# Rolled chunk loops and other steps for three of ScalarE's operations in a bidirectional Mamba block with a gated FFN

## The chip, the cores and the metric

The kernel runs on one core of a Trainium2 chip. The metric is the device time of one launch in microseconds (us); the median of three runs is 5121.57 us. Engines are called as the profile calls them: PE is TensorE, DVE is VectorE, ACT is ScalarE, POOL is GpSimd, SP is SyncE, which issues DMAs here.

## What is computed

The input x is 2 x 4096 x 256. A layer norm with a modulation of its own per batch goes into two Mamba layers, one of which reads the sequence backwards; the mean of their sigmoids is normalised and added back with a gain. A second modulated norm and a ternary-weight FFN follow.

```
h = layernorm(x) * (1 + ca) + sa
# _mamba(h), once forwards, once on the reversed sequence:
xi, z = split(h @ in_proj.T);  xi = silu(causal_conv4(xi) + conv_b)
dt, B, C = split(xi @ x_proj.T);  dt = softplus(dt @ dt_w.T + dt_b)
h_t = exp(dt_t * A) * h_(t-1) + (dt_t * xi_t) * B_t        # 512 channels x 16 states
y_t = sum over states(h_t * C_t) + xi * D;  y = (y * silu(z)) @ out_proj.T
d = layernorm(0.5 * (sigmoid(y_f) + sigmoid(y_b))) * ln_g + ln_b + h
x = x + ga * d
h = layernorm(x) * (1 + cb) + sb
x = x + gb * w3(gelu(h2(gelu(h1(silu(w1(h)) * w2(h))))))   # 256 -> 1024 -> 1024 -> 1024 -> 256
```

## The kernel before

There are three stages: a setup, the Mamba stage, and the FFN. In each one, every engine has its own instruction stream in an order that is written out by hand, and semaphores tie the streams together.

The sequence is cut into 8 chunks of 512 tokens, with two batches, so 16 chunks make a pass. The Mamba stage has two passes: the first runs backwards over the sequence, the second forwards and joins both. So there are 32 chunks, and each engine's program is a `body(ch)` for each of them between a prologue and a flush. `schedule` calls the body; before the change it does so 32 times, with constants. The FFN has its own `schedule` of 16 bodies.

Within a chunk, the state is worked off in 32 units k: a state index for two of the four groups of 128 channels. A unit has two scans, so 64 steps number the work of a chunk, 0 to 63. For each step ACT computes a decay, exp(dt * A), into one of three PSUM banks (`decay`, L925; `SLOT` says which bank, and step 63 takes bank 1, as step 61 does), and DVE scans with it (`scan`, L1180). POOL multiplies the scans' other input (`weigh_b`, L1030), up to four units ahead. Four units later the state is multiplied by C: in 26 units by DVE (`weigh_c`, L1189), with C spread over the partitions by PE (L695), in 6 by POOL (L1041). PE turns and sums the result in PSUM (L713) and adds the skip term (L725). ACT copies y out (`evacuate`, L881) at the steps of `EVAC = (43, 11)`, the second half of a chunk at step 11 of the next chunk.

Besides this, the engines do for the next chunk what stands before its scans, and for the last one what stands behind them. The tables at the head of the file say at which step. Those that matter here are of ACT: `AT_XI` for the Silu of the convolved input (L844), `AT_ZS` for the Silu of the gate z (`z_silu`, L869), four entries for four channel groups, and `AT_XD` for the scaling of the skip term (`scale_skip`, L854). Within step k, ACT's body first does decay k, then the copies of y, then the tail of the last chunk, the front of the next, the xi Silu, the z Silu, the xD scaling, and every fourth step it saves states (L861). Exp and Silu are in different function tables: a change from one to the other costs a table load (ACT_TABLE_LOAD), which the compiler puts ahead of the first operation that needs it.

DVE uses a z Silu in `gate` (L1146): of channel groups 0 and 1 at steps 48 and 49 of the chunk itself, of groups 2 and 3 at steps 15 and 19 of the next.

A wait is written as `wait_ge(semaphore, value)` with the value from `ch.at(per_chunk, offset)`. If the chunk's number is a constant, the value is one too. An instruction holds one wait; further ones become EVENT_SEMAPHORE instructions of the engine's sequencer.

```
        wait(act, S["scan"], ch.at(STEPS, k - since_slot(k) + 1))
        act.activation(DA[SLOT[k]], dt[...], ACT.Exp, scale=...)       # decay k
```

The program of the FFN on PE stands twice, for weights that are exact after rounding and for others, and PE branches to one of them at L1394.

Of the kernel before, what the change touches and what calls it, by code (L numbers as in the profile page):

```python
# [12 lines left out]
BATCH, SEQ, DM = 2, 4096, 256  # L13
# [3 lines left out]
NC = SEQ // T  # L17
NCH = BATCH * NC
NPASS = 2
NALL = NPASS * NCH  # L20
# [38 lines left out]
ND, NP = len(D_UNITS), len(P_UNITS)  # L59
ACT_LAG, DVE_LAG = 3, 2  # L60
EVAC = (43, 11)
AT_XI, AT_ZS = (24, 24, 31, 31), (20, 20, 62, 62)
AT_XN, AT_NORM_Y = 27, 6
AT_EXP = (48, 53)
AT_LNP = (49, 54)
NORM_STAT, NORM_AGGR, RSTD_S, BASE_S = 6, 7, 11, (16, 19, 22)
AT_XD = (14, 15, 16, 18)
ADD_S = (27, 2)
U_S = (31, 6)
JOIN_Y, JOIN_STAT, JOIN_AGGR, JOIN_VAR, JOIN_RSTD = 25, 25, 26, 27, 30  # L70
# [256 lines left out]
def mamba(nc, a, bank, ident, cols, mod, gain, norm_c, x_v, yb_v, x1_v, xn_v, b_dram, c_dram, w_raw, s_raw, S):  # L327
# [10 lines left out]
    with ExitStack() as c:  # L338
# [81 lines left out]

        def schedule(eng, body, flush, prologue):
            prologue(Chunk(0, 0, 0))
            for n in range(NALL):
                body(Chunk(n // NCH, n % NCH // BATCH, n % BATCH))
            flush(Chunk(NPASS - 1, NC - 1, 1))

        def joins(ch, k):
# [23 lines left out]
        def _(sp):  # L451
# [125 lines left out]
            def flush(ch):  # L577
# [3 lines left out]
                sp.wait_ge(S["y_out"], ch.at(16, 16))  # L581

            schedule(sp, body, flush, prologue)

        @block.tensor
        def _(pe):
# [164 lines left out]
            def flush(ch):  # L752
# [6 lines left out]
                for g in range(STEPS):  # L759
                    tail(ch, g)  # L760

            schedule(pe, body, flush, prologue)

        @block.scalar
        def _(act):
# [79 lines left out]
            def scale_skip(ch, g):  # L846
                for m in range(KI):
                    if g == AT_XD[m]:
                        if m == 0:
# [114 lines left out]
            def flush(ch):  # L964
# [5 lines left out]
                norm_y(ch)  # L970

            schedule(act, body, flush, prologue)

# [256 lines left out]
def ffn(nc, sem, sbuf, bank, ident, mod, gain, norm_c, fcol, any_odd, w_raw, s_raw, x1_v, out_v):  # L1231
# [15 lines left out]
    with ExitStack() as c:  # L1247
# [53 lines left out]
            wait(eng, drain[b], k)  # L1301

        def schedule(eng, body):
            for n in range(NCH):
                body(Chunk(0, n // BATCH, n % BATCH))

        @block.sync
        def _(sp):
# [21 lines left out]
        def _(pe):  # L1330
            def program(one_pass):
# [57 lines left out]

                turn(Chunk(0, 0, 0))  # L1390
                schedule(pe, body)

            odd = pe.value_load(any_odd[:, :])
# [6 lines left out]
        def _(act):  # L1400
# [38 lines left out]

            norm_out(Chunk(0, 0, 0))  # L1440
            schedule(act, body)

        @block.gpsimd
# [123 lines left out]
```

## Time and profile before

| | us |
|---|---|
| median of three runs (5120.54 to 5126.73) | 5121.57 |
| the profiled execution | 5121.57 |
| its span, from the first to the last instruction | 5119.8 |
| DVE busy, Mamba and all | 4012.2 |
| ten chunks of the second pass, 2256.6 to 3376.0 | 1119.4 |
| DVE busy in them | 1102.8 |

Times in rows are microseconds from the span's start, durations in the busy groups nanoseconds where marked. In a row of the timeline the first number is the start and the second the length; "x2" merges two instructions that follow each other; "[1.00 <-PE bank L725]" says that the engine was idle 1.00 us before and what ended it. An engine name with a q (PEldq, DVEq) is its sequencer. Instructions of an engine overlap a little in these rows, so DVE's scans of 1.26 us start 1.17 to 1.19 apart. Chunk 24 of the Mamba stage, a steady one of the second pass, starts at 2816.28; its decay 12 is at 2834.63 and its scan 12 at 2836.03.

### The profile page before, as it was taken

The page shows a single profiled execution, that of the slowest core. Times are in us where ns is not written, and L with a number is a line of the kernel's source. Part 1 is how long each engine was busy: PE and PEld are TensorE (multiplying, and loading weights), DVE is VectorE, ACT ScalarE, POOL GpSimd, SP SyncE. Part 2 cuts the span into 40 slices and gives each one's busy share as a digit, 9 for nine tenths or more (in the row PEclk, how much of TensorE's full clock was granted, in tenths as well). Part 3 has the DMA queues.
Part 4 walks back from the last instruction along what each step waited for, and adds up shares of the span by engine and source line. Part 5 has one row for each costly group of instructions (what it writes and reads, how often), then busy time and mean ns, then how long its engine had stood idle before and what let it go on. Part 6 is the DMA issues. An engine that isn't in the chain of part 4 may idle for free. (4 is left out here: it accounts for less than half of the span.)

```text
span 5119.8 us, 62187 instructions
## 1 busy us (share of the span) xinstructions
PE 4413.2 (86%) x22858; PEld 3184.6 (62%) x22858; DVE 4012.2 (78%) x4136; ACT 3310.4 (65%) x5411; POOL 3472.8 (68%) x1621
## 2 busy tenths in 40 slices
PE   3788888888888888888888888888679999999999
PEld 1455556555556555555555555555568888888887
DVE  4699999999999999999999999999923333333332
ACT  4777777777777777777777777777534444444343
POOL 5899999999999999999999999999810000000000
PEclk7899999999999999999999999999889999999999
DMA  4533333333333233233232333322230000000000
GB/s 146 190 112 114 106 110 106 120 112 106 107 115 108 104 106 117 105 110 119 105 104 108 110 108 111 120 104 100 83 116 17 9 17 9 17 9 17 9 17 9
DMA packets 161715, 449.29 MB, mean 88 GB/s; under 512 B 13376, under 2 KB 97728, under 8 KB 126784
## 3 DMA queue, kind: packets, MB, share of 16 engines
q1 hardware_dynamic: 160512, 433.74, 24.4%
q10 hardware_dynamic: 896, 11.54, 0.7%
q8 instruction: 182, 2.98, 0.2%
q14 instruction: 125, 1.02, 0.1%
HBM read 401.19 MB, written 55.57 MB: 89 GB/s over the span
## 5 line engine op out<-in xcount | busy, mean ns | idle before, releaser
L1030 POOL TENSOR_TENSOR m_dBx<-m_u,m_Bs 128x1024 f32<-128x1024 f32 x1024 | 2395.1, 2367 | 10.0 <-DVE m_h L1180 5.4
L1180 DVE TENSOR_TENSOR_SCAN m_h<-bank,m_state,m_dBx 128x512 f32<-128x512 f32 x1792 | 2187.9, 1263 | 49.1 <-ACT bank L925 43.4
L925 ACT ACTIVATE bank<-m_dt,cols 128x512 f32<-128x512 f32 x2048 | 1389.2, 691 | 641.9 <-DVE m_h L1180 639.0
L713 PEld LDWEIGHTS bank<-ident,m_h 128*128 128x128 f32 x8192 | 1010.4, 147 | 604.4 <-issue 330.4
L713 PE MATMUL bank<-ident,m_h 128*128 128x128 f32 x8192 | 1257.0, 284 | 127.9 <-DVE m_h L1189 125.7
L1189 DVE TENSOR_TENSOR m_h<-m_h,bank 128x1024 f32<-128x1024 f32 x832 | 993.7, 1194 | 8.5 <-PE bank L695 6.3
L695 PE MATMUL bank<-ident,m_Ct 128*128 128x128 f32 x3328 | 554.6, 292 | 419.0 <-DVE m_h L1189 416.1
L695 PEld LDWEIGHTS bank<-ident,m_Ct 128*128 128x128 f32 x3328 | 383.4, 143 | 842.5 <-DVE m_h L1189 697.5
L1447 POOL TENSOR_TENSOR mv<-mv,norm_c 128x4 f32<-128x4 f32 x16 | 3.2, 201 | 1216.3 <-DVE mv L1465 1216.3
L1041 POOL TENSOR_TENSOR m_h<-m_h,m_Cs 128x1024 f32<-128x1024 f32 x192 | 454.5, 2367 | 160.8 <-ACT m_state L861 160.6
L599 PE MATMUL bank<-m_hT,m_w_in 128*128 128x512 f32 x1024 | 535.4, 608 | 20.2 <-ACT m_hT L787 20.1
L599 PE MATMUL bank<-m_xpre,m_diag 128*128 128x512 f32 x1024 | 526.8, 599 | 0.0
L1335 PE MATMUL bank<-gb,h 128*128 128x512 f32 x2048 | 483.6, 397 | 0.0
L1335 PE MATMUL bank<-ga,h 128*128 128x512 f32 x2048 | 482.4, 396 | 0.0
L1480 DVE TENSOR_TENSOR ga<-raw,ga 128x512 fp32r<-128x512 f32 x256 | 176.0, 688 | 365.6 <-ACT raw L1407 364.1
L1335 PEld LDWEIGHTS bank<-ga,h 128*128 128x128 f32 x2048 | 385.7, 188 | 94.2
L1335 PEld LDWEIGHTS bank<-gb,h 128*128 128x128 f32 x2048 | 384.6, 188 | 92.7
L1180 DVE TENSOR_TENSOR_SCAN m_h<-bank,m_dBx 128x512 f32<-128x512 f32 x256 | 297.3, 1204 | 67.8 <-ACT bank L925 64.3
L1480 DVE TENSOR_TENSOR gb<-raw,gb 128x512 fp32r<-128x512 f32 x128 | 88.4, 691 | 321.3 <-ACT raw L1407 321.3
L1405 ACT ACTIVATE gb<-bank,fcol 128x512 fp32r<-128x512 f32 x128 | 88.2, 689 | 293.7 <-PE bank L1335 293.7
L1405 ACT ACTIVATE ga<-bank,fcol 128x512 fp32r<-128x512 f32 x128 | 88.2, 689 | 290.8 <-PE bank L1335 290.8
L680 PE MATMUL bank<-m_w_out,m_z 128*128 128x256 f32 x1024 | 264.3, 382 | 1.9 <-DVE m_z L1146 1.1
(125 smaller groups left out, 5087.3 us busy)
## 6 DMA issues: line engine op xcount, KB each, us to landing
m_Bs<-b_dram SPq DMA_DIRECT2D x256, 1024.0 KB, 4.7
m_Cs<-c_dram SPq DMA_DIRECT2D x192, 256.0 KB, 3.3
m_xy<-in_x SPq DMA_DIRECT2D x16, 512.0 KB, 7.1
xn_dram<-m_xn SPq DMA_DIRECT2D x16, 512.0 KB, 5.5
x_dram<-m_base SPq DMA_DIRECT2D x16, 512.0 KB, 7.1
yb_dram<-m_ysb SPq DMA_DIRECT2D x16, 512.0 KB, 7.4
m_xn<-xn_dram SPq DMA_DIRECT2D x16, 512.0 KB, 3.8
m_xy<-yb_dram SPq DMA_DIRECT2D x16, 512.0 KB, 5.4
```

Source lines behind the costliest of these rows:

```text
L599: mm = pe.matmul(FB[BANK[i]][0:rows, :], lhsT, rhs, start=(k == 0), stop=(k == kn - 1))
L680: mm = pe.matmul(FB[BANK[J_OUT[i]]][:, (r // 2) * DM:(r // 2 + 1) * DM], z[:, q, k, s * P:(s + 1) * P], w_out[:, k, :], start=(k == 0), st ...
L695: mm = pe.matmul(CB[:, t * P:(t + 1) * P], Ct[:, ch.batch, t, s:s + 1].broadcast_to((P, P)), ident[:, :], start=True, stop=True, is_transp ...
L713: mm = pe.matmul(YB[b][:, o:o + P], h[:, k % NH, m, tok:tok + P], ident[:, :], start=(s == 0 and o == 0), stop=False, is_transpose=True, s ...
L925: act.activation(DA[SLOT[k]][:, :], dt[:, ch.batch, m, :], ACT.Exp, scale=cols[:, ch.ps, col:col + 1]).then_inc(S["da"], 1)
L1030: pool.tensor_tensor(dBx[:, k % NDBX, :, :], u[:, ch.batch, m, :], Bs[:, k // BP % 2, k % BP, :].unsqueeze(1).broadcast_to((P, 2, T)), ALU ...
L1041: pool.tensor_tensor(o, o, Cs[:, n % 2, :].unsqueeze(1).broadcast_to((P, 2, T)), ALU.mult).then_inc(S["weigh_p"], 1)
L1180: dve.tensor_tensor_scan(h[:, k % NH, m, flip(ch)], DA[SLOT[i]][:, flip(ch)], dBx[:, k % NDBX, m, flip(ch)], initial, ALU.mult, ALU.add).t ...
L1189: dve.tensor_tensor(o, o, CB[:, :].unsqueeze(1).broadcast_to((P, 2, T)), ALU.mult).then_inc(S["weigh_d"], 1)
L1335: return pe.matmul(out, lhsT, rhs, start=start, stop=stop)
L1405: act.activation(dst, bank[b][:, :], func, **args).then_inc(S["hi"], 1)
L1480: dve.tensor_tensor(dst[:, 1], raw[:, j % XR, :], dst[:, 0].bitcast(F32), ALU.subtract).then_inc(S["lo"], 1)
```

## The change

Each pass of `schedule` is now written as its first two bodies, a loop `Fori(1, NC - 1)` of two bodies that runs six times, and the last two bodies; so is the FFN's. Every engine has its own loop counter and branches for itself; there is no barrier. In the loop the chunk's number is a register, and so are the values waited for. The tables change in two entries.

```diff
-AT_XI, AT_ZS = (24, 24, 31, 31), (20, 20, 62, 62)
+AT_XI, AT_ZS = (24, 24, 31, 31), (12, 12, 57, 57)
-AT_XD = (14, 15, 16, 18)
+AT_XD = (14, 16, 18, 20)
...
-            for n in range(NALL):
-                body(Chunk(n // NCH, n % NCH // BATCH, n % BATCH))
+            for ps in range(NPASS):
+                for d in range(BATCH):
+                    body(Chunk(ps, 0, d))
+                with eng.Fori(1, NC - 1) as c:
+                    for d in range(BATCH):
+                        body(Chunk(ps, c, d))
+                for d in range(BATCH):
+                    body(Chunk(ps, NC - 1, d))
...
-            for n in range(NCH):
-                body(Chunk(0, n // BATCH, n % BATCH))
+            for d in range(BATCH):
+                body(Chunk(0, 0, d))
+            with eng.Fori(1, NC - 1) as c:
+                for d in range(BATCH):
+                    body(Chunk(0, c, d))
+            for d in range(BATCH):
+                body(Chunk(0, NC - 1, d))
```

ACT before, a steady chunk from the copy of y at step 11 (L881) to the xD scaling of step 14; L925 is a decay, L799 a copy of the next chunk's projection:

```order
L881 COPY m_acc<-bank 128x512 x2
L799 COPY m_xpre<-bank 128x512
L925 ACTIVATE bank<-m_dt,cols 128x512 x2
L799 COPY m_xpre<-bank 128x512
L804 COPY m_halo<-m_xpre 128x12
L925 ACTIVATE bank<-m_dt,cols 128x512
L854 ACTIVATE m_xD<-m_xi,cols 128x512
```

ACT now, the first chunk in the loop from the same place, where lines are six higher (L931 is the decay, L875 the z Silu) and REGISTER_ALU computes a value to wait for:

```order
L805 COPY m_xpre<-bank 128x512
L130 REGISTER_ALU
L931 ACTIVATE bank<-m_dt,cols 128x512
L415 REGISTER_ALU
L875 ACT_TABLE_LOAD
L875 ACTIVATE m_z<-m_z 128x512
L415 REGISTER_ALU
L875 ACTIVATE m_z<-m_z 128x512
L130 REGISTER_ALU
L931 ACT_TABLE_LOAD
L931 ACTIVATE bank<-m_dt,cols 128x512
```

Two Silus and two table loads now stand between decays 12 and 13, which followed each other.

ACT before, steps 59 to 63 of a chunk; L815 is a copy of the next chunk's z, L869 the z Silu:

```order
L925 ACTIVATE bank<-m_dt,cols 128x512 x2
L815 COPY m_z<-bank 128x512
L925 ACTIVATE bank<-m_dt,cols 128x512 x2
L869 ACT_TABLE_LOAD
L869 ACTIVATE m_z<-m_z 128x512 x2
L861 COPY m_state<-m_h 128x4
L925 ACT_TABLE_LOAD
L925 ACTIVATE bank<-m_dt,cols 128x512 x4
```

ACT now, steps 57 to 59 of the first chunk in the loop (L821 is the copy of z, L867 the save):

```order
L931 ACTIVATE bank<-m_dt,cols 128x512
L415 REGISTER_ALU
L875 ACT_TABLE_LOAD
L875 ACTIVATE m_z<-m_z 128x512
L415 REGISTER_ALU
L875 ACTIVATE m_z<-m_z 128x512
L130 REGISTER_ALU
L931 ACT_TABLE_LOAD
L931 ACTIVATE bank<-m_dt,cols 128x512
L411 REGISTER_ALU
L821 COPY m_z<-bank 128x512
L867 COPY m_state<-m_h 128x4
```

The group stood between decays 62 and 63 and stands between 57 and 58.

DVE now, the end of the first pass's loop (L1186 is the scan, L1195 the weighing; the rows before have the same scans and weighing without the REGISTER_ALU and the branch):

```order
L1183 REGISTER_ALU
L1184 REGISTER_ALU
L1186 SCALAR_TENSOR_TENSOR m_h<-bank,m_state,m_dBx 128x512
L1184 REGISTER_ALU
L1186 SCALAR_TENSOR_TENSOR m_h<-bank,m_state,m_dBx 128x512
L1193 REGISTER_ALU
L1195 TENSOR_TENSOR m_h<-m_h,bank 128x1024
L426 REGISTER_ALU
L426 COMPARE_AND_BRANCH
```

The branch stands between the weighing behind scans 62 and 63 and the next chunk's scan 0, every second chunk. One iteration on DVE has 511 instructions, of which 295 are REGISTER_ALU and 204 run on the engine; two chunks before had about 254 waits in their place. The number of table loads is the same, 285 in the Mamba stage in all and 18 in an iteration.

## Rows read from the trace of the kernel before

**Rows 1.** The page, busy us, share of the span and instructions of each engine.
```profile
PE 4413.2 (86%) x22858; PEld 3184.6 (62%) x22858; DVE 4012.2 (78%) x4136; ACT 3310.4 (65%) x5411; POOL 3472.8 (68%) x1621
```

**Rows 2.** Busy time by stretch: ten chunks of the second pass.
```profile
2256.60:3376.00 1119.40, 941.69 (x5160) 638.10 (x5160) 1102.81 (x1032) 844.14 (x1411) 1058.07 (x481) 0.96 0.31 109
```

**Rows 3.** The waits: us in total, times, longest us.
```profile
DVE m_h L1180 <- ACT bank L925: 107.7, 97, 55.5
```

**Rows 4.** Line L1180 in chunk 24: what ended its idle time, us, times.
```profile
  ACT bank L925: 1.6, 3
```

**Rows 5.** Timeline of ACT, chunk 24, steps 11 to 14: start, length.
```profile
2831.51 0.69 ACT L925 ACTIVATE bank<-m_dt,cols 128x512 f32<-128x512 f32 x1 [1.38 <-DVE m_h L1180]
2833.20 1.07 ACT L881 COPY m_acc<-bank 128x512 f32<-128x512 f32 x2 [1.00 <-PE bank L725]
2834.16 0.61 ACT L799 COPY m_xpre<-bank 128x512 f32<-128x512 f32 x1
2834.63 1.33 ACT L925 ACTIVATE bank<-m_dt,cols 128x512 f32<-128x512 f32 x2
...
2837.29 0.71 ACT L854 ACTIVATE m_xD<-m_xi,cols 128x512 f32<-128x512 f32 x1
```

**Rows 6.** Timeline of DVE, chunk 24, scans 8 to 13.
```profile
2830.20 4.80 DVE L1180 TENSOR_TENSOR_SCAN m_h<-bank,m_state,m_dBx 128x512 f32<-128x512 f32 x4
2834.92 1.19 DVE L1189 TENSOR_TENSOR m_h<-m_h,bank 128x1024 f32<-128x1024 f32 x1
2836.03 2.45 DVE L1180 TENSOR_TENSOR_SCAN m_h<-bank,m_state,m_dBx 128x512 f32<-128x512 f32 x2
```

**Rows 7.** Timeline of ACT, chunk 24, steps 20 to 24.
```profile
2846.78 1.28 ACT L869 ACT_TABLE_LOAD   x1
2848.08 1.15 ACT L869 ACTIVATE m_z<-m_z 128x512 f32<-128x512 f32 x2
2849.24 1.28 ACT L925 ACT_TABLE_LOAD   x1
2850.54 1.30 ACT L925 ACTIVATE bank<-m_dt,cols 128x512 f32<-128x512 f32 x2
...
2853.63 0.69 ACT L925 ACTIVATE bank<-m_dt,cols 128x512 f32<-128x512 f32 x1 [0.48 <-DVE m_h L1180]
```

**Rows 8.** Timeline of DVE, chunk 24, scans 25 and 63.
```profile
2858.83 1.28 DVE L1180 TENSOR_TENSOR_SCAN m_h<-bank,m_state,m_dBx 128x512 f32<-128x512 f32 x1 [0.57 <-ACT bank L925]
...
2925.90 1.28 DVE L1180 TENSOR_TENSOR_SCAN m_h<-bank,m_state,m_dBx 128x512 f32<-128x512 f32 x1 [0.66 <-ACT bank L925]
```

**Rows 9.** Timeline of ACT, chunk 24, decay 62.
```profile
2920.62 0.69 ACT L925 ACTIVATE bank<-m_dt,cols 128x512 f32<-128x512 f32 x1 [0.48 <-DVE m_h L1180]
```

**Rows 10.** Timeline, chunk 8 of the first pass: ACT's decay 57, DVE's scan 58.
```profile
1136.32 0.69 ACT L925 ACTIVATE bank<-m_dt,cols 128x512 f32<-128x512 f32 x1 [0.79 <-DVE m_h L1180]
...
1141.97 1.27 DVE L1180 TENSOR_TENSOR_SCAN m_h<-bank,m_state,m_dBx 128x512 f32<-128x512 f32 x1
```

**Rows 11.** The branches of lines L1394 and L176: ns min/median/max, first and last start.
```profile
L1394 PEldq COMPARE_BRANCH  x1: 5091/5091/5091, 3753.4 to 3753.4; - x1
...
L176 DVEq COMPARE_BRANCH  x1: 47/47/47, 75.2 to 75.2; - x1
```

**Rows 12.** The page, DMA queues of instructions: packets, MB, share.
```profile
q8 instruction: 182, 2.98, 0.2%
q14 instruction: 125, 1.02, 0.1%
```

**Rows 13.** DVE's sequencer (L1178) and scans 0 and 2 of chunk 25.
```profile
L1178 DVEq EVENT_SEMAPHORE  x1: 50/50/50, 2926.5 to 2926.5; - x1
2928.21 2.45 DVE L1180 TENSOR_TENSOR_SCAN m_h<-bank,m_state,m_dBx 128x512 f32<-128x512 f32 x2
L1178 DVEq EVENT_SEMAPHORE  x1: 50/50/50, 2929.1 to 2929.1; - x1
2931.69 2.45 DVE L1180 TENSOR_TENSOR_SCAN m_h<-bank,m_state,m_dBx 128x512 f32<-128x512 f32 x2
L1187 DVEq EVENT_SEMAPHORE  x832: 21/21/21, 176.4 to 3719.0; - x167
```

**Rows 14.** PE in the FFN: its sequencer's wait (L1342) and the next chunk's first matmul.
```profile
L1342 PEldq EVENT_SEMAPHORE  x1: 51/51/51, 3934.0 to 3934.0; - x1
3936.13 1.09 PE L1335 MATMUL bank<-hT,w 128*128 128x512 f32 x4
```

## The prediction, made before the result was known

> **What bounds the kernel now.** I read the page first. Its busy line gives VectorE (DVE) 4012.2 us of a span of 5119.8 [rows 1], but that is a mean over two stages. So the next view was the busy time by stretch: in ten chunks of the second Mamba pass, 1119.40 us long, DVE works 1102.81, GpSimd (POOL) 1058.07, TensorE (PE) 941.69 and ScalarE (ACT) 844.14 [rows 2]. DVE is busy 98.5% of a chunk of 111.9 us; the engine next to it, POOL, has 6 us a chunk to spare. Whatever adds idle time to DVE in the Mamba stage is added to the kernel. The list of waits shows what its little idle time is: the scans of L1180 wait 107.7 us for ACT's decays of L925, of which 55.5 is one wait before the first scan; the rest, 52.2 us, comes in 96 waits [rows 3]. One chunk alone shows three of them, 1.6 us together [rows 4], and 31 chunks repeat the pattern: 31 x 1.6 = 50. In the FFN stage the chain of waits runs through PE's matmuls of L1335 alone, so PE is the bound there.
>
> The scans of a chunk are numbered 0 to 63, and so are ACT's decays, one for each scan. ACT puts a decay into one of three banks, so it can be three scans ahead of DVE and no more. The three pauses of DVE are before scan 25 (0.57 us) and before scan 63 (0.66 us) [rows 8], and 0.37 before scan 44, which the change doesn't touch. The first two stand behind a Silu group: a table load, two Silus, a second table load, before the next decay can run.
>
> **The change part by part.** Moved: the gate's Silus (z) from steps 20 and 62 to steps 12 and 57, and the skip scalings (xD) from 14, 15, 16, 18 to 14, 16, 18, 20. Added: loops, which hold 6 of the 8 chunk pairs of each pass and of the FFN.
>
> *What a Silu group costs.* Table load at 2846.78, Silus from 2848.08, table load at 2849.24, next decay at 2850.54 [rows 7]: 3.76 us between the end of one decay and the start of the next. The count of table loads stays as it is (18 in a loop's two chunks, 9 a chunk), so only the places matter.
>
> *Silus at step 12 (steady chunk).* ACT is late just there, since at step 11 it copies the previous chunk's y out of PSUM, and that copy has to wait 1.00 us for PE; then come another copy and decays 12 and 13, from 2834.63 on [rows 5]. DVE starts scans 12 and 13 from 2836.03 [rows 6], the second 1.19 later, at 2837.22. So ACT's lead is 1.3 us, not three scans. With the group between the decays: decay 12 ends at 2835.33, the group takes it to 2839.10, decay 13 takes 0.69, and scan 13 can start at 2839.82: DVE idles 2.60 us. This is behind a wait for PE that is tied to DVE's own earlier work (the last weighing of the previous chunk), so ACT can't be earlier. Behind it ACT has copies, two decays and one xD where DVE has scan 13 and a weighing, some 2.3 us each: I find no second stall and expect ACT to be three scans ahead again by step 19, as now. 31 chunks have such a predecessor (chunk 0 has no y to copy, and I give it nothing): 31 x 2.60 = **+80.6**. From below: if ACT had its full lead at 12, nothing would be seen at all (rival 3); from above 31 x 3.76 = 117.
>
> *Silus at step 57 instead of 62.* Decay 62 starts at 2920.62 after an idle 0.48 us [rows 9], so ACT has its full lead there, and scan 63 waits all the same: from the start of decay 62 DVE has three scans and one weighing to do, 4.7 us, and ACT the decay, the group, a save of states and decay 63, 5.3 us. At 57 DVE has three scans and two weighings: decay 57 starts at 1136.32, ends at 1137.01, the group takes it to 1140.77, decay 58 is done at 1141.46, and scan 58 starts at 1141.97 [rows 10]. It fits, by 0.5 us. The z copy of step 58 and decay 59 behind it take 1.3 us, to 1142.8; scan 59 starts at 1143.2. Decay 63 then runs without a group ahead of it: 31 x 0.66 = **-20.5**. Bounds: 0 and -20.5.
>
> *Step 25 stays.* Without the Silus of step 20 ACT has more time, but it doesn't need it: before decay 24 it already idles 0.48 us for DVE [rows 7], so it has its full lead, and the pause of 0.57 comes from the xi Silus at step 24 alone. I take 0; the other end is -31 x 0.57 = -17.7. The xD scalings (0.71 us each [rows 5]) go to steps where ACT has that idle time, and PE wants them only at steps 20 and later: 0, and with the cover gone at most what the stall at 25 has.
>
> *The back edges.* Each engine now branches back 5 times a loop: 10 times in Mamba, 5 in the FFN. Trace of before: a compare-and-branch of DVE to the code right behind it takes 47 ns, PE's branch over the other FFN program takes 5091 ns [rows 11]. What of it shows on DVE: the sequencer reaches the wait ahead of a chunk's first scan at 2926.5, and the scan starts at 2928.21; two scans further on these are 2929.1 and 2931.69 [rows 13]. It is 1.7 to 2.6 us ahead, and works off the queued weighing meanwhile. 5.1 - 2.1 = 3.0 us idle: 10 x 3.0 = **+30**. Bounds 0 and 10 x 5.1 = 51. The other engines branch in the same moments: ACT has decay 63 out two scans and two weighings (4.6 us) ahead of scan 0, POOL is up to four products ahead, PE's next spread of C is wanted two weighings and four scans after its last, 6 to 7 us; each is covered by DVE's pause, and would cost about 1 us without it.
>
> In the FFN PE's sequencer waits for the next chunk's first bank at 3934.0 and its matmul starts at 3936.13 [rows 14]: 2.1 us ahead. 5 x (5.09 - 2.13) = **+15**; bounds 0 and 25. ACT and DVE branch there too, but PE can fill six banks (about 1 us each) before it needs them.
>
> The Trainium skill (page "Runtime: NRT & Kernel Launch", section "Instruction fetch mechanics") says that a taken branch whose target is not in the two-page window waits for a DMA of the target page; the 5091 ns row agrees, and by that rule the sum is the one I make. The Trainium skill (page "Advanced Engine Details and Errata", section "Control Flow Timing") gives about 108 ns for a compare-and-branch; by that figure the 45 us of back edges would be an estimated 1.6, which is rival 1, and the row of 47 ns goes with it.
>
> *The register arithmetic.* A wait's target is now computed: 295 register instructions in DVE's iteration where about 250 plain waits go, that is some 180 more sequencer instructions for 204 that work. Plain waits take 21 and 50 ns there [rows 13], and I take 0.1 us from one to the next. The sequencer's lead of 1.7 us or more covers three of them per instruction: 0. If nothing covered them: 12 iterations x 180 x 0.1 = 216 us. Where PE is late for ACT's y copies (steps 11 and 43), added instructions can't hide: 24 chunks x 2 x 0.1 = **+5**, bounds 0 and 15.
>
> Sum: 80.6 - 20.5 + 30 + 15 + 5 = 110.1. The profiled execution took 5121.57 us (span 5119.8), which is the median of the runs too; 5121.6 + 110.1 = 5231.7, say **5232 us**.
>
> **The rivals.**
> 1. *Branches cost nothing* (prefetched, or the target is still there). For: 47 ns on DVE. Against: 5091 ns on PE [rows 11]. 5232 - 45 = 5187.
> 2. *Register work is not covered.* Then every scan pair is longer by 0.5 us or so and DVE looks idle for nothing at all: 5232 + 216 = 5448. Against: the lead in rows 13.
> 3. *The group at step 12 is covered*, since PE hands over y earlier than I think or scan 13 is later. The stall of 80.6 falls away: 5232 - 81 = 5151. Against: rows 5 and 6, where the lead is 1.3 us.
> 4. *Faster.* One mechanism, ACT's lead at the Silu groups: if ACT enters step 12 with three scans of lead, then the pauses at 63 and 25 both go (-20.5 - 17.7) and none comes. It decides from the start of the y copy at step 11: it would have to lie 2.6 us before 2833.20. And the back edges have to be free, or their 45 us eat it up. 5121.6 - 38 + 5 = 5089. Hardly anything in the profile speaks for it, apart from ACT's share of 75%.
>
> **How the numbers follow.** Forecast 0.60, rival 1 0.16, rival 2 0.05, rival 3 0.10, rival 4 0.05, and 0.04 for a mixture that ends within 0.2% (10 us), about what a measurement of this kernel can tell from no change. The terms' bounds around the forecast give 5182 to 5272, with something for pauses that add to each other 5285. Rival 3 at 5151 is taken in: 5150 to 5285 leaves out rivals 2, 4 and the mixture, 0.14. Faster 0.05, same 0.04, slower 0.91.
>
> **What would show it.** Right: a new pause of DVE before scan 13 of about 2.6 us in 31 chunks, by ACT's decay; none before 63; 0.57 before 25 still there; compare-and-branches of 4 to 5 us on each engine, with DVE idle about 3 us at 10 chunk starts and PE about 3 at five in the FFN; a period of about 113.8 us for a chunk of pass 1 and 15 us more in the FFN. The unrolled chunks at either end of a pass should show the pause at 13 and no branch. Wrong: scans without idle time at 13 (rival 3), branches under 1 us (rival 1), or a gap of some 0.2 us before all scans, which would be the register work.

## The result, and the profile after

The changed kernel takes 5217.07 us (median of four runs, 5212.81 to 5227.92), the kernel before 5124.15 us in the same session: ratio 1.0185, 95% interval 1.0167 to 1.0203, so it is 93 us slower. The forecast was 110 us slower (5232, range 5150 to 5285).

The changed lines add six lines to the Mamba stage and eleven to the FFN's: the scan is L1186 now (L1180 before), ACT's decay L931 (L925), the weighing L1195, the z Silu L875, the loop of the Mamba stage L426 and that of the FFN L1312.

The page of the changed kernel, its parts on busy time and on DMA queues (queue, kind, packets, MB, share):

```profile
PE 4437.9 (85%) x22858; PEld 3195.8 (61%) x22858; DVE 4016.2 (77%) x4136; ACT 3307.8 (63%) x5411; POOL 3475.1 (67%) x1621
...
q8 instruction: 226, 3.70, 0.3%
q14 instruction: 177, 1.45, 0.1%
```

Against [rows 1] the engines do the same work, to the instruction: x4136 on DVE. DVE's busy time is 4.0 us longer, 2.9 of it in one small operation that the section on the experiments comes back to; nearly all the rest of the 93 us is idle time, of DVE in the Mamba stage and of PE in the FFN.
The waits of the changed kernel (engine, tile, line, what it waited for; us, times, longest):

```profile
DVE m_h L1186 <- ACT bank L931: 188.2, 106, 55.8
```

[Rows 3] have 107.7 us in 97 waits there: 80.5 us more, in nine more waits (31 come before scan 13 and 10 before scan 0, 32 go before scan 63). Taken scan by scan (a chunk's scans are numbered 0 to 63), the idle time of DVE ahead of each changed so:

| DVE idles before | before, us | after, us | difference | predicted |
|---|---|---|---|---|
| scan 13, 31 chunks | 0 | 78.6 | +78.6 | +80.6 |
| scan 63, 32 chunks | 21.7 | 0 | -21.7 | -20.5 (31 chunks) |
| scan 25, 31 chunks | 18.6 | 18.5 | -0.1 | 0 |
| scan 0, 10 chunks behind a back edge | 0 | 24.5 | +24.5 | +30 |
| weighing of step 3, 2 of these chunks | 0 | 1.3 | +1.3 | 0 |
| Mamba stage, measured | | | +83.3 | +95 (with 5 of registers) |
| FFN stage, measured | | | +10.8 | +15 |

The stages are measured from the trace: the FFN begins 3752.8 us into the span before and 3836.1 after, and takes 1366.9 and 1377.7 us. The five rows of pauses sum to 82.6 of the 83.3 us.

The first row of the table is one pattern, 31 times. Timeline of ACT and then of DVE, chunk 25 of the changed kernel, steps 12 to 14 (start, length, in square brackets the idle time before it and who ended it):

```profile
3015.76 0.72 ACT L931 ACTIVATE bank<-m_dt,cols 128x512 f32<-128x512 f32 x1
3016.49 1.28 ACT L875 ACT_TABLE_LOAD   x1
3017.79 1.15 ACT L875 ACTIVATE m_z<-m_z 128x512 f32<-128x512 f32 x2
3018.96 1.28 ACT L931 ACT_TABLE_LOAD   x1
3020.25 0.69 ACT L931 ACTIVATE bank<-m_dt,cols 128x512 f32<-128x512 f32 x1
...
3017.16 1.27 DVE L1186 TENSOR_TENSOR_SCAN m_h<-bank,m_state,m_dBx 128x512 f32<-128x512 f32 x1
3020.98 1.28 DVE L1186 TENSOR_TENSOR_SCAN m_h<-bank,m_state,m_dBx 128x512 f32<-128x512 f32 x1 [2.55 <-ACT bank L931]
```

Read it by its ends: decay 12 is done at 3016.48 and decay 13 starts at 3020.25. The 3.77 us between are the group: two table loads of 1.28 us each, and 1.15 us for the Silus. Decay 13 is done at 3020.94, and scan 13 starts 0.04 later. DVE had one scan, 1.27 us, to fill the time. One line for the whole chunk says that nothing else came: L1186 in chunk 25 of the changed kernel, what ended its idle time, us and times, where [rows 4] had 1.6 in 3:

```profile
  ACT bank L931: 3.5, 3
```

(2.55 at scan 13, 0.57 at 25, 0.33 at 44.) A chunk of the second pass without an edge takes 113.8 us, the figure forecast.

The second pattern is the back edge. The sequencers' loop instructions of L426 at the edge ahead of chunk 8 (duration ns min/median/max, first and last start us), and then timelines of ACT and DVE over the same stretch:

```profile
L426 SPq COMPARE_BRANCH  x1: 45/45/45, 1051.7 to 1051.7; - x1
L426 SPq FUSED_REGOPS  x1: 50/50/50, 1051.9 to 1051.9; - x1
L426 ACTq COMPARE_BRANCH  x1: 45/45/45, 1054.3 to 1054.3; - x1
L426 PEldq COMPARE_BRANCH  x1: 5951/5951/5951, 1055.5 to 1055.5; - x1
L426 DVEq COMPARE_BRANCH  x1: 63/63/63, 1056.1 to 1056.1; - x1
L426 PEldq FUSED_REGOPS  x1: 50/50/50, 1061.5 to 1061.5; - x1
L426 ACTq FUSED_REGOPS  x1: 50/50/50, 1061.7 to 1061.7; - x1
L426 DVEq FUSED_REGOPS  x1: 63/63/63, 1062.2 to 1062.2; - x1
...
1061.87 1.91 ACT L931 ACTIVATE bank<-m_dt,cols 128x512 f32<-128x512 f32 x3 [6.97 <-issue]
...
1057.58 1.19 DVE L1195 TENSOR_TENSOR m_h<-m_h,bank 128x1024 f32<-128x1024 f32 x1
1062.60 2.46 DVE L1186 TENSOR_TENSOR_SCAN m_h<-bank,m_state,m_dBx 128x512 f32<-128x512 f32 x2 [3.83 <-ACT bank L931]
```

Here is a trap for a reader of durations. Only PE shows the wait for code as the *length* of its branch, 5951 ns. DVE's branch reads 63 ns and ACT's 45, but the instruction behind it, a register operation that waits for nothing, starts 6.1 and 7.4 us later: there the wait is a gap between two rows. SP's next one starts 0.2 us later: it doesn't wait. Over all ten edges of the Mamba stage the time from branch to next instruction is 2.8 to 6.1 us on DVE, 3.7 to 7.4 on ACT, 4.1 to 6.4 on PE (the longer ones all in the first pass), and 0.17 to 0.34 on POOL and SP.

At eight of the ten edges scan 0 starts 0.03 us behind the end of ACT's decay. At the other two (chunks 6 and 20) it starts 0.29 us behind DVE's own first loop instruction, and ACT's decay was done before. Counted from that moment of DVE's, ACT's later code adds 0.1 to 1.2 us an edge, 4.6 of the 24.5 us.

### The profile page after: what moved, and what is told of

The parts are those of the page before. It is cut to its first block and busy times, and to the rows that moved or that the text cites. A ratio compares the mean times of both kernels' runs of the same rounds, so it can differ in the third digit from the quotient of the medians.

```text
span 5213.8 us, 70922 instructions
## 1 busy us (share of the span) xinstructions
PE 4437.9 (85%) x22858; PEld 3195.8 (61%) x22858; DVE 4016.2 (77%) x4136; ACT 3307.8 (63%) x5411; POOL 3475.1 (67%) x1621
## 5 line engine op out<-in xcount | busy, mean ns | idle before, releaser
L1186 DVE TENSOR_TENSOR_SCAN m_h<-bank,m_state,m_dBx 128x512 f32<-128x512 f32 x1792 | 2187.9, 1263 | 125.4 <-ACT bank L931 119.0
L931 ACT ACTIVATE bank<-m_dt,cols 128x512 f32<-128x512 f32 x2048 | 1389.0, 690 | 714.5 <-DVE m_h L1186 658.9
L1195 DVE TENSOR_TENSOR m_h<-m_h,bank 128x1024 f32<-128x1024 f32 x832 | 993.9, 1195 | 7.7 <-PE bank L701 7.1
L1186 DVE TENSOR_TENSOR_SCAN m_h<-bank,m_dBx 128x512 f32<-128x512 f32 x256 | 297.2, 1204 | 73.6 <-ACT bank L931 69.2
```

Of the source, the lines that this page charges most:

```text
L931: act.activation(DA[SLOT[k]][:, :], dt[:, ch.batch, m, :], ACT.Exp, scale=cols[:, ch.ps, col:col + 1]).then_inc(S["da"], 1)
L1186: dve.tensor_tensor_scan(h[:, k % NH, m, flip(ch)], DA[SLOT[i]][:, flip(ch)], dBx[:, k % NDBX, m, flip(ch)], initial, ALU.mult, ALU.add).t ...
L1195: dve.tensor_tensor(o, o, CB[:, :].unsqueeze(1).broadcast_to((P, 2, T)), ALU.mult).then_inc(S["weigh_d"], 1)
```

## The experiments

**The two halves of the change, each alone.** The first kernel keeps the unrolled program and takes only the new tables; the second has the loops with the old tables.

```
-AT_XI, AT_ZS = (24, 24, 31, 31), (20, 20, 62, 62)      tables_only: these two lines,
+AT_XI, AT_ZS = (24, 24, 31, 31), (12, 12, 57, 57)      and no loop
-AT_XD = (14, 15, 16, 18)                               loops_only: the loops,
+AT_XD = (14, 16, 18, 20)                               and not these two lines
```

> The new tables (z Silus at steps 12 and 57, xD at 14, 16, 18, 20) in the unrolled program. Theory A (the two parts are independent; the Silu group at step 12 stands behind the copy of y and costs 2.53 us a chunk, the one at 57 is free): pause before scan 13 of 2.55 us in 31 chunks, none before 63, 0.57 before 25, none at chunk starts; about 5124 + 79 - 21 = 5182. Theory B (the pause at 13 is in part made by the rolled program, whose computed waits hold ACT or PE back there): pause at 13 clearly under 2.5 us, time 5130 to 5165.

> The loops with the old tables. Theory A (late code at the back edges, nothing else): pauses before scan 0 in ten chunks, 2.5 us each, and 2.1 us of PE at five places of the FFN; the pauses at 25, 44 and 63 as in the unrolled kernel; 5124 + 25 + 11 = 5160. Theory B (computed waits cost all along): chunks in the loop longer than those outside by over 0.5 us apart from the pause at their start, time above 5170.

Tables only: 5179.26 us (5174.91 to 5181.23), ratio 1.0106, interval 1.0089 to 1.0123. In its trace 78.6 us stand before scan 13 in 31 chunks, none before 63, 18.6 before 25, and nothing at a chunk's start; the moved xD scalings have no pause of their own. Loops only: 5157.34 us (5150.9 to 5158.98), ratio 1.0063, interval 1.0046 to 1.0080; 17.3 us before scan 0 behind the ten edges, 3.9 before the weighings of step 3, 21.7 before scan 63 as before, and an FFN 9.5 us longer. The scans' waits for ACT's decays, first in the kernel with the tables alone, then in that with the loops alone:

```profile
DVE m_h L1180 <- ACT bank L925: 165.2, 96, 56.1
```

```profile
DVE m_h L1186 <- ACT bank L931: 124.0, 106, 55.8
```

The kernel before took 5120.77 in that session: 58.5 + 36.6 = 95 us, and the two together cost 93. By the ratios it is 1.69% for 1.85%, with intervals that overlap. The halves add, as far as these runs can tell. The price of an edge is not quite the same in both kernels: 21.2 us before scan 0 and step 3 with the loops alone, 25.8 with the tables too. And with computed waits in every loop body, the loops-only kernel has no new pause that isn't behind an edge, and a chunk of its second pass without an edge takes 111.9 us, as before: register arithmetic costs nothing that shows.

**Is it the table loads?** The unrolled kernel with the new tables, where the z group of step 12 runs as plain copies and so without its two table loads. It leaves out the Silu of channel groups 0 and 1, so it doesn't compute the block:

```
-                        act.activation(o, o, ACT.Silu)...
+                        act.activation(o, o, ACT.Copy if m < 2 else ACT.Silu)...
```

> As tables_only, but the two z Silus of step 12 are plain copies, so the gate lacks its Silu for channel groups 0 and 1, and no table is loaded at that step. Theory A (the two table loads, 2.57 us, are what scan 13 waits for; the group without them takes 1.2 us, which is ACT's lead): pause at 13 of 0 to 0.1 us, about 5182 - 77 = 5105. Theory D (the pause is due to where the work stands behind the y copy and PE, whatever its length): a pause of over 1 us stays, above 5135.

5108.81 us, ratio 0.9971, interval 0.9960 to 0.9982: 70.5 us less than with the loads. The pause before scan 13 is gone; 6.8 us came before scan 14 in twelve chunks of the second pass, where POOL's product ends last. Two activations and all their waits are still there, and the two copies take 1.16 us where the two Silus took 1.15, so the price is that of the loads at a place where ACT leads by one scan.

**Is the edge a fetch of code?** The changed kernel with a prefetch hint for the loop's head issued on each engine in the body:

```
-                with eng.Fori(1, NC - 1) as c:
+                with eng.bass.Fori(1, NC - 1, engines=(eng.engine,), hint_back_edge=True) as c:
```

> The changed kernel with a prefetch hint for each loop's back edge, at the top of every iteration, and nothing else changed. Theory A (DVE, ACT and PE wait at the back edge for code that is not there): the time from the branch to the next instruction falls from 4 to 7 us to under 1, the pauses before scan 0 and the idle time of PE in the FFN go, 5217 - 36 = 5181. Theory C (the pause at the edge is the price of branching itself, of the loop's first register instructions or of queues that run empty): nothing changes by more than 5 us.

5187.64 us, ratio 1.0126, interval 1.0109 to 1.0143: 29.4 us less than the changed kernel's 5217.07, by the two ratios 30, and 7 us more than the 5181 expected. At the same edge as above (line L426, the kernel with the hint):

```profile
L426 PEldq COMPARE_BRANCH  x1: 340/340/340, 1050.6 to 1050.6; - x1
...
L426 DVEq COMPARE_BRANCH  x1: 68/68/68, 1051.2 to 1051.2; - x1
L426 DVEq BRANCH_PREFETCH_HINT  x1: 39/39/39, 1051.7 to 1051.7; - x1
L426 DVEq FUSED_REGOPS  x1: 63/63/63, 1051.8 to 1051.8; - x1
```

And its page has, for the 226 and 177 packets of the changed kernel:

```profile
q8 instruction: 173, 2.83, 0.2%
q14 instruction: 137, 1.11, 0.1%
```

PE's 5951 ns are 340, DVE's 6.1 us are 0.6, and no scan 0 behind an edge waits; the weighings of step 3 still do, 3.4 us in three chunks. It is code that the edges wait for. But two chunks where there was nothing before now wait, both right behind a loop's exit. DVE in chunk 14 of that kernel, step 11:

```profile
1747.58 3.63 DVE L1186 TENSOR_TENSOR_SCAN m_h<-bank,m_state,m_dBx 128x512 f32<-128x512 f32 x3
1753.41 1.22 DVE L1195 TENSOR_TENSOR m_h<-m_h,bank 128x1024 f32<-128x1024 f32 x1 [2.21 <-issue]
```

The last scan before it was done at 1751.2, and PE's spread of C for it at 1750.7: nothing that the profile shows was missing, so I read this "issue" as a sequencer without instructions. Chunk 30 has 2.3 us at step 11 and 3.9 at step 14, there for ACT's decay: together 8.4 us, about the size of what the time lies above 5181. The likely reading, which no run took apart, is that the hint pulls in the loop's head at the exit as well, where the code behind the loop was wanted.

**Whose code is late?** The hint on ACT's back edges alone:

```
+ ... hint_back_edge=eng is nc.scalar ...
```

> The changed kernel with the prefetch hint on ACT's back edges only. Theory A1 (as the prediction said: DVE's own late code sets the pause at a chunk's start): 5217, the pauses before scan 0 stay near 2.5 us. Theory A2 (ACT branches 1.8 us earlier but waits longer, and its decay 0 is what scan 0 waits for; DVE's own code comes at most 0.5 us earlier): pauses of 0.5 to 2.5 us stay, 5207 to 5215. Theory A3 (ACT's late code alone makes the pauses): no pause before scan 0, 5217 - 25 = 5192.

5218.54 us, ratio 1.0185, interval 1.0167 to 1.0203: nothing gained. The pauses are those of theory A2, the time that of A1. ACT's edge now takes under a us; scan 0 still waits, 15.3 us over the ten edges for 24.5, and the weighings of step 3, which wait for PE, went from 1.3 to 4.8, with 4.3 more at a loop's exit. Now it is DVE's own code: at all ten edges scan 0 starts 0.29 us behind DVE's first loop instruction. (The list of waits puts 14.5 of the 15.3 us down to POOL's product, but ahead of chunk 8 that product had been done for 0.47 us when scan 0 started.) So ACT's and DVE's code come within 1.2 us of each other, and PE's close to them: taking one out of the race leaves most of the wait to the other two.

**Groups at 57, and at 25 and 57.** Since the pause at 63 had gone as forecast, the z group at 57 was tried without the one at 12, in the unrolled kernel; in the first of the two kernels the x group moved from 24 to 25 as well.

```
-AT_XI, AT_ZS = (24, 24, 31, 31), (20, 20, 62, 62)
+AT_XI, AT_ZS = (25, 25, 31, 31), (20, 20, 57, 57)      z57_xi25
+AT_XI, AT_ZS = (24, 24, 31, 31), (20, 20, 57, 57)      z57
```

> The unrolled kernel with the z Silus at steps 20 and 57 and the first xi Silus at step 25 instead of 24. Theory A (a Silu group fits where ACT has its full lead and DVE has three scans and two weighings to do, and doesn't fit with three scans and one): the pauses at 63 (21 us in all) and at 25 (18.5 us) go and none comes: 5121 - 39 = 5082. Theory E (the pause only moves: a group is 0.6 us too long wherever it stands): pauses of 0.5 us before scans 26 and 58, time 5115 to 5121.

> Unrolled kernel before; only the last two z Silus move from step 62 to step 57 (AT_ZS 20, 20, 57, 57), everything else as before. Theory K (the pause goes where the group no longer finds VectorE close behind ScalarE, and what then comes next is GpSimd's product for scan 14 in the second pass): the pause at scan 63 goes (-21.1 us), that at scan 25 stays (18.6 us), nothing new at scan 28, at most 7 us at scan 14 in the second pass: 14 to 21 us less than the kernel before, about 5104. Theory L (the four activations of norm_x at step 27 are what ate the gain of the kernel with groups at 25 and 57, whatever the group at 25 does): 15 us of new pauses before scan 28 in the first pass as well, about 5115.

Both groups moved: 5104.68 us, ratio 0.9964, interval 0.9951 to 0.9977. The pauses at 25 and 63 (40.3 us) are gone, but 15.5 us came before scan 28 in 14 chunks of the first pass, 6.7 before scan 14 in 12 chunks of the second, 3.0 before weighings of step 53. The ledger closes to within a us: -40.3 + 15.5 + 6.7 + 3.0 = -15.1, and the Mamba stage is 14.7 us shorter. I had expected more than twice that. Only the z group moved: 5107.58 us, ratio 0.9973, interval 0.9963 to 0.9984, by -21.7 + 7.2 at scan 14 + 1.8 at step 53 = -12.7, where the Mamba stage is 16.6 us shorter: of the 4 us between, 1.7 are less busy time of DVE, and the rest stays unassigned. The band of 14 to 21 us less that I had written down holds its 15.

What sits at scan 14 of the second pass is another engine. Timelines of POOL and DVE, chunk 22 of the kernel with both groups moved:

```profile
2602.63 2.40 POOL L1019 TENSOR_TENSOR m_u<-m_dt,m_xi 128x1024 f32<-128x1024 f32 x1
2604.95 2.41 POOL L1063 TENSOR_TENSOR m_ysb<-m_ysb,gain 128x1024 f32<-128x1024 f32 x1
2607.27 4.73 POOL L1030 TENSOR_TENSOR m_dBx<-m_u,m_Bs 128x1024 f32<-128x1024 f32 x2
...
2609.78 2.46 DVE L1180 TENSOR_TENSOR_SCAN m_h<-bank,m_state,m_dBx 128x512 f32<-128x512 f32 x2 [0.54 <-issue]
```

POOL goes from one product into the next without idle time, the first of the two dBx products is done at about 2609.7 (half of the 4.73 us), and scan 14 starts 0.09 us later. "issue" here hides a wait for POOL: ACT's decay 14 had been done for 2.8 us, and in the trace of the kernel with the copies at step 12 the same pause is put down to POOL by name. A DVE that comes sooner meets the engine that had 6 us a chunk to spare on the mean ([rows 2]), and none of it here.

**The four activations at step 27.** At step 27 ACT also normalizes the x of the chunk two ahead (norm_x, in the first pass only, 2.08 us). Moving it tells whether it ate the gain.

```
-AT_XN, AT_NORM_Y = 27, 6
+AT_XN, AT_NORM_Y = 36, 6        zx_xn36
+AT_XN, AT_NORM_Y = 29, 6        zx_xn29   (both with the groups at 25 and 57)
```

> Groups at 25 (x) and 57 (z), and norm_x, four activations of the chunk two ahead that only the first pass has, moved from step 27 to step 36. Theory K: the 15.5 us before scan 28 in 14 chunks of the first pass go, nothing in their place; the 6.7 us before scan 14 of the second pass stay, since GpSimd's product ends last there: about 5104.7 - 15.5 = 5089. Rival L: the four activations (2.0 us of ScalarE) cost wherever a group stands within a few steps ahead; at step 36 they are five behind the x group of step 31, and the pause only moves to scans 36 to 38: about 5104.

5202.48 us, ratio 1.0154, interval 1.0141 to 1.0168: 98 us *more*, where I expected 15 less. POOL and DVE in chunk 5:

```profile
804.32 2.34 POOL L1000 TENSOR_TENSOR m_base<-m_xn,gain 128x1024 f32<-128x1024 f32 x1 [11.02 <-ACT m_xn L905]
806.62 4.64 POOL L1030 TENSOR_TENSOR m_dBx<-m_u,m_Bs 128x1024 f32<-128x1024 f32 x2
...
809.05 2.46 DVE L1180 TENSOR_TENSOR_SCAN m_h<-bank,m_state,m_dBx 128x512 f32<-128x512 f32 x2 [6.59 <-issue]
```

POOL's product L1000 takes m_xn and stands in POOL's queue ahead of the dBx products of the coming scans. It stood there for 11.02 us, and DVE, out of products, for 6.6 (14 chunks: 92.9 us before scan 34, and 29.3 more before scans 38 and 40, less the 15.5 before scan 28 and some smaller ones). I had looked at who is late behind the moved activations and not at who waits for them. POOL's buffers covered 4.4 of the 11 us, so a smaller move was open.

> Groups at 25 (x) and 57 (z), and norm_x at step 29 instead of 27 (at 36 GpSimd's product L1000, which waits for m_xn ahead of the dBx products, stopped it for 11.02 us and VectorE for 6.6). Theory M (ScalarE's lead is one account: the groups at 25 and 31 and the four activations between them take out more than the scans between pay in, so a later place for the four only moves the pause): scan 28 waits no more, since ScalarE reaches decay 28 some 2.0 us sooner; scan 32, behind the group of step 31, which in the kernel with norm_x at 27 began 0.13 us after its decay ended, then comes 1.07 - 0.13 = 0.9 us before it: 0.9 x 14 = 13 us of new pauses for 15.5 lost, about 5104.7 - 2 = 5103. GpSimd idles 3 to 4 us before L1000, which its lead covers (11.02 cost 6.6, so 4.4 were covered). Rival K (only the distance behind the group matters): 15.5 us gone and nothing at 32, about 5089. Rival N (GpSimd's wait reaches VectorE): pauses before scans 33 to 36, slower than 5105.

5098.64 us, ratio 0.9953, interval 0.9940 to 0.9967: the lowest median of all, with an interval that overlaps that of norm_x at step 27 (0.9951 to 0.9977), so a gain over it isn't shown. No scan 28 waits; instead 16.1 us stand before scan 32 in the same 14 chunks. DVE in chunk 5, at scan 28 with norm_x at 27 (first line), at scan 32 with norm_x at 29 (second):

```profile
756.16 2.46 DVE L1180 TENSOR_TENSOR_SCAN m_h<-bank,m_state,m_dBx 128x512 f32<-128x512 f32 x2 [1.07 <-ACT bank L925]
```

```profile
763.32 2.46 DVE L1180 TENSOR_TENSOR_SCAN m_h<-bank,m_state,m_dBx 128x512 f32<-128x512 f32 x2 [1.08 <-ACT bank L925]
```

That is what theory M forecast: ACT's lead is an account, and the two groups and four activations between 25 and 31 draw 1.1 us more than the scans pay in. The order only says where it shows. Of the six us gained by the medians, where 2 were forecast, 2.4 are those no longer lost at step 53, and DVE's busy time is 4.0 us shorter, 2.8 of it in the small operation below, of which none to three of 16 instances take 3.7 us, differently in each trace.

**Loops without a loss.** The loops, the hint, and the tables with groups at 25 and 57 (xD at its old steps):

> Loops, as in the changed kernel, with the prefetch hint on every back edge, and the tables of the kernel with groups at 25 and 57. Theory A (the terms add): the kernel with hint and the change's tables took 5187.6; its 72.5 us before scan 13 go, and the waits of steps 25 and 63 stay away as in the unrolled kernel with these tables, while 25 us of new ones come at 28, 14 and 53, of which the change's tables had step 25's 18.5: 5187.6 - 72.5 + 25 - 18.5 = 5122 or somewhat less, bounds 5108 to 5125: level with the kernel before, with a seventh of its instructions. Rival: each hint at a back edge fetches at a moment when ScalarE has no lead left; then pauses of 1 us and more before scan 0 remain, and the time is 5130 or above.

5113.05 us, ratio 0.9979, interval 0.9970 to 0.9988: inside the bounds of 5108 to 5125 but below the 5122 I had summed. Its waits: 14.1 before scan 28, 7.2 before 14, 2.3 at step 3 behind edges, 4.4 behind the two exits. A looped program that is no slower than the unrolled one before is to be had, at some 8 us above the same tables unrolled.

**A small instruction that takes 1.4 us.** In the second pass L1169 (128x4 elements, x16) takes 1.4 us in most chunks and 0.16 in two; its slowest examples, 3.7 us, make single chunks 2.3 us longer.

```
-dve.tensor_scalar(mv[:, :, 2], mv[:, :, 1], 1 / 16, EPS, ALU.mult, ALU.add)
+dve.scalar_tensor_tensor(out=mv[:, :, 2], in0=mv[:, :, 1], scalar=1 / 16, in1=norm_c[:, 0, :], op0=ALU.mult, op1=ALU.add)    stt
-EVAC = (43, 11)
+EVAC = (44, 11)                                        stt_evac44, with the line above
```

> z57_xi25, and the small operation of DVE at L1169 (variance / 16 + eps, 128 x 4) written as a scalar_tensor_tensor with eps from a tile. As a tensor_scalar it takes 1.4 us in most chunks of pass 1 and 3.7 in a few, where its inputs are 16 numbers wide at most. Theory F (in this form it waits for GpSimd's running instruction to end): it takes about 0.2 us in the other form, 5082 - 20 = 5062. Theory G (the time is that of a slow form or of the semaphore chain): no change beyond 3 us.

> stt, with the first copy of y at step 44 instead of 43, so that decay 44 runs ahead of ACT's wait for PE. Theory A: the pause before scan 44 (0.34 us in each of 31 chunks, 11 us) goes, since decay 45 has one scan more of time: 5062 - 11 = 5051. Theory H (PE waits for that copy and DVE then waits for PE): pauses before weighings of L1189 take its place, 5062 or more.

With the other form (on top of groups at 25 and 57) 5103.73 us for 5104.68, and the instruction still takes 1.4 us, once 3.75: its form isn't it. What it waits for stands in the kept traces. POOL and DVE in the kernel before, around three of its sixteen instances:

```profile
2912.36 2.35 POOL L1041 TENSOR_TENSOR m_h<-m_h,m_Cs 128x1024 f32<-128x1024 f32 x1
2913.36 1.38 DVE L1169 TENSOR_SCALAR m_mv<-m_mv 128x4 f32<-128x4 f32 x1
...
3586.31 2.33 POOL L1030 TENSOR_TENSOR m_dBx<-m_u,m_Bs 128x1024 f32<-128x1024 f32 x1
3584.98 3.70 DVE L1169 TENSOR_SCALAR m_mv<-m_mv 128x4 f32<-128x4 f32 x1
...
3697.92 0.16 DVE L1169 TENSOR_SCALAR m_mv<-m_mv 128x4 f32<-128x4 f32 x1
```

The first ends 0.03 us behind the POOL product that was running when it began, the second 0.03 us behind the product after that, and the third had no POOL product beside it. In this trace, in that of stt and in four others it is so for every instance: 14 of 16 end 0.02 to 0.03 us behind a POOL product, and the two that meet none take 0.16 to 0.20 us. Theory F had the wait right, and was wrong that the other form escapes it. Why it is sometimes the end of the next product and not of the running one no run took apart.

With the y copy at 44 as well 5100.81 us, ratio 0.9961, interval 0.9947 to 0.9976: the 10.9 us of pauses before scan 44 that stt has are gone, and 5.7 us stand before the weighing of step 45 in 30 chunks. The interval overlaps that of stt (0.9948 to 0.9977), so a gain isn't shown. Both expectations of a large gain fell.

## Why the prediction was right, and where it missed

*The bound.* Right: the work of each engine stayed, and new idle time of DVE in the Mamba stage came out as time, us for us (82.6 of pauses summed, 83.3 measured).

*Silus at step 12, +80.6.* Right, 78.6 in the 31 chunks named. The working held at each point ([rows 5 to 7]): a group of 3.77 us for 3.76, a lead of one scan, 2.55 idle for 2.60. The kernel with copies in place of the Silus shows that the loads are the cause.

*Silus at step 57, -20.5.* Right, -21.7, in 32 chunks and not 31, since chunk 31 has such a group too; no scan 58 or 59 waits in a steady chunk, with the 0.5 us of room that [rows 10] had promised. But this term's good value hung on the pause at 13: where ACT isn't late at 13, 7 us of the 22 come back before scan 14 by POOL (z57, copy12). In the changed kernel DVE waits at 13 anyway and POOL catches up.

*Step 25, 0.* Right, 18.5 for 18.6.

*Back edges in the Mamba stage, +30.* This term was mis-sized, and two of its steps were wrong. It measured 24.5 us before scan 0 and 1.3 behind it. I took one branch time, 5.1 us, from PE's one branch, and one lead, 2.1 us; the edges differ, 2.67 to 3.83 us idle in the first pass and 0.90 to 2.38 in the second. Wrong first: I said that DVE's own branch sets the pause and that it covers ACT's. ACT's fetch is the longer (7.4 for 6.1 us at chunk 8), and at eight of the ten edges its decay is what releases scan 0, though it adds only 4.6 us in all to what DVE's own code costs; the run with ACT's hint alone shows the two near a tie, with PE close behind.
*FFN, +15.* Mis-sized: 10.8. The lead was right (2.13 us forecast; at 4185.3 PE branches, and its matmuls end at 4187.5), but the five branches take 3.45 to 3.83 us and not 5.09, and PE idles 1.55 to 1.89 us at each, 8.4 us in all. The other 2.4 us are busy time of PE, 1346.6 us in the stage for 1344.2; from 4185 to 4195 its granted clock is 0.83. PE, the branch and the gap, changed kernel:

```profile
L1312 PEldq COMPARE_BRANCH  x1: 3832/3832/3832, 4185.3 to 4185.3; - x1
...
4182.83 4.71 PE L1346 MATMUL bank<-w,ga 128*128 128x256 f32 x38
4189.43 1.83 PE L1346 MATMUL bank<-hT,w 128*128 128x512 f32 x5 [1.89 <-issue]
```

The price of a branch was taken from a single row ([rows 11]), with other traffic on the queues at that moment; the range should have had it as an unknown of 3.5 to 7.

*Registers, 0 on DVE and +5 on PE.* 0 is right for DVE. The 5 did not show: the pause at 13, which stands behind the y copy of step 11, is no longer than without the loops (78.6 us in both), and the one before scan 44 isn't either (11.0 for 11.6).

*The rivals.* Rival 1 (free branches) is what the hint makes true by other means, and its 5187 meets the 5187.64 of that run, in part by luck: that run pays 8.4 us behind the exits, and its pauses at 13 are shorter by 6. Rival 3 fell with the 78.6 us, rival 2 with the absence of gaps between scans. Rival 4 had one half right: without a group at 12 and with one at 25 both old pauses go, but 25 of the 40 us come back elsewhere. In all, the forecast of 110 us is some 17 above the measured 93: the back edges of Mamba and the FFN are 8 too high together, the registers 5, the group at 12 two and that at 57 one.

*What would show it.* "Compare-and-branches of 4 to 5 us on each engine" was wrong as a way to look: only PE's rows have that length.

## What to carry to other kernels

Ahead of moving a block of work on a helper engine, find its lead at the new place (the start of its instruction against that of the consumer's), and write down who waits for the moved work, on every engine: the first gave 2.60 us for 2.55, the lack of the second cost 98 us in one try. A gain on a consumer that is 98% busy lasts only until the next engine's room is used up: of 40.3 us of waits removed, 15 stayed gone, and new pauses elsewhere account for the rest to within a us. Loops cost a fetch of code at each back edge on every engine with a long body (32 KB and more here); look for them in the gap behind the branch. Here a prefetch hint took them away, for 4 to 8 us at the exits. And a small instruction that is slow for its size may be waiting for another engine: compare its end with the ends on the others.

## What was not expected of the hardware

TensorE's clock. Each edge stops PE for some us, and the granted clock is low when it resumes, though not only there. Stretches around the edge ahead of chunk 8, changed kernel (us, then busy time of PE, PEld, DVE, ACT, POOL; granted clock, DMA share, GB/s):

```profile
1040.00:1055.00 15.00, 11.20 (x62) 6.91 (x60) 15.00 (x14) 11.93 (x20) 14.84 (x7) 1.00 0.26 102
1055.00:1061.50 6.50, 1.52 (x12) 1.29 (x12) 3.77 (x4) 0.00 (x0) 6.50 (x4) 0.90 0.52 165
1061.50:1066.00 4.50, 3.40 (x15) 3.01 (x16) 3.40 (x3) 3.01 (x6) 4.50 (x3) 0.50 0.03 7
1066.00:1072.00 6.00, 6.00 (x30) 5.25 (x29) 6.00 (x7) 3.98 (x8) 4.01 (x3) 0.63 0.50 179
```

PE worked 1.5 of 6.5 us, and then its clock is 0.50 for the next 4.5 us, the lower of its two levels (1.2 of 2.4 GHz), and 0.63, a mix, for six more. But the start of chunk 8 has such a clock in the kernel before too, where there is no branch (it starts at 1041.40):

```profile
1040.00:1044.50 4.50, 3.08 (x15) 2.96 (x15) 4.50 (x5) 2.21 (x5) 4.50 (x3) 0.50 0.22 77
```

From 1 us before scan 0 to 3.5 us behind it the granted clock is 0.50 to 0.71 at all ten edges of the changed kernel, and 0.50 to 1.00 at the same ten chunk starts before. So an edge makes the low clock regular there; it isn't alone in causing it. Nor are the edges what makes PE's busy time 25 us longer (4437.9 against 4413.2 in [rows 1]): the kernel with the loops alone has the same ten edges, clocks of 0.50 to 0.61 at them, and 4413.6 us. The source stays open. DVE's scans don't wait for it here; whether a kernel that PE bounds pays for it no run tells.

The other one is that a fetch isn't one number: the same branch of the same body costs DVE 4.1 to 6.1 us in the first pass and 2.8 to 3.5 in the second, ACT 6.3 to 7.4 and 3.7 to 6.0. With the loops alone the same branches of DVE cost 3.2 to 4.0 us in the first pass, so it differs between kernels as well. What makes the difference no run took apart.
